# Layer 0's stacked weights folded before tile 0, and half of the next tile's left rows made in the middle of a tile

## The edit

The load of the stacked weights moves from SyncE's queue, behind tile 1's loads, to ScalarE's queue at the start. Their fold (VectorE), rounding (ScalarE) and rest (VectorE) move from tiles 0 and 1 into the stage before tile 0. In a tile, half 0 of the next tile's left rows and the direct rows are made between `round_short` and `round1(1)` instead of behind `round1(2)`. A wait is added to `products_short`, which the earlier left rows make necessary. The spreads of tiles 0 and 1 are as they were.

```diff
--- before.py
+++ after.py
@@ -398,7 +398,6 @@
             sp.dma_start(w1s[:, PAIR + UNIT:, :], w1_blocks[:, 2 * PAIR + UNIT:, :]).then_inc(w1_in[1], 16)
             sp.wait_ge(x_written[1], 32)
             load_x(sp, 1, [1])
-            sp.dma_start(w0_st, w0_stacks).then_inc(w0_stack_in, 16)
             for t in range(2, 4):
                 sp.wait_ge(gathered[t], 16 * GATHERS)
                 for copy in range(2):
@@ -547,6 +546,7 @@
 
             act.dma_start(select_in, selection).then_inc(select_loaded, 16)
             act.dma_start(w0_ab, w0_pairs).then_inc(w0_in, 16)
+            act.dma_start(w0_st, w0_stacks).then_inc(w0_stack_in, 16)
             act.wait_ge(select_loaded, 16)
             for k, n, offset, step in ((UNIT + 1, 1, 0, LEFT0_STEP), (0, UNIT, 0, RIGHTS), (UNIT, 1, HALF, RIGHTS)):
                 nc.scalar.activation(select[:, k:k + n, :], view(select_in, offset, [[1, n], [step, GROUPS], [1, FIELDS]]),
@@ -562,6 +562,8 @@
             round_x(1)
             keep_rights(0, 0)
             round_weights(slice(0, PAIR + UNIT))
+            act.wait_ge(stack_folded, 1)
+            nc.scalar.activation(wp[0:STACK, :, :], w0[0:STACK, KIND_STACK:KINDS, :], ACT.Copy).then_inc(wp_high, 1)
             keep_rights(0, 1)
             keep_left(1)
             keep_rights(1, 0)
@@ -578,16 +580,13 @@
                 if t in SET_AT:
                     round_set(SET_AT.index(t))
                 round_short(t)
+                if t + 1 < TILES:
+                    hidden_out(t + 1, 0)
+                    direct_out(t + 1)
                 round1(1, t)
                 round1(2, t)
                 if t + 1 < TILES:
-                    hidden_out(t + 1, 0)
-                    direct_out(t + 1)
                     hidden_out(t + 1, 1)
-                if t == 0:
-                    act.wait_ge(stack_folded, 1)
-                    nc.scalar.activation(wp[0:STACK, :, :], w0[0:STACK, KIND_STACK:KINDS, :],
-                                         ACT.Copy).then_inc(wp_high, 1)
                 if t:
                     last_out(t - 1)
             last_out(LAST)
@@ -676,6 +675,7 @@
                 hidden, x = operands(SHORT, t, PAIR)
                 if t == 0:
                     dve.wait_ge(rights_kept, 2 * SPREAD)
+                at_least(dve, short_low, t)
                 nc.vector.tensor_tensor(zc, hidden, x, ALU.mult).then_inc(short_made, 1)
 
             def low_short(t):
@@ -714,11 +714,15 @@
             dve.wait_ge(w0_folded, 1)
             nc.vector.tensor_copy(w0[0:FIELDS, 0, :], w0_ab[0:FIELDS, 0, 0, :]).then_inc(w0_folded, 1)
             low_x(0)
+            dve.wait_ge(w0_stack_in, 16)
+            nc.vector.tensor_tensor(w0[:, KIND_STACK:KINDS, :], w0_st[:, 0, :, :], w0_st[:, 1, :, :],
+                                    ALU.add).then_inc(stack_folded, 1)
             products_spread(0, 0)
             low_x(1)
             products_spread(0, 1)
             products_alone(0)
             low_weights(slice(0, PAIR + UNIT))
+            low_stack()
             for h in range(2):
                 products_spread(1, h)
             products_alone(1)
@@ -745,11 +749,6 @@
                 products1(2, t)
                 if t == 0:
                     sum_direct(t)
-                    dve.wait_ge(w0_stack_in, 16)
-                    nc.vector.tensor_tensor(w0[:, KIND_STACK:KINDS, :], w0_st[:, 0, :, :], w0_st[:, 1, :, :],
-                                            ALU.add).then_inc(stack_folded, 1)
-                if t == 1:
-                    low_stack()
             sum_last(LAST - 1)
             low1(1, LAST)
             low1(2, LAST)
```

## What the kernel has to compute

```python
e = stack([tbl_f[ids[:, f]] for f in range(32)], axis=1)       # 1024 x 32 x 64
def _cin(x, weights, biases):
    hidden = x
    for i, (w, b) in enumerate(zip(weights, biases)):          # two layers of 128 outputs
        z = einsum('bhd,bfd->bhfd', hidden, x).reshape(B, hidden.shape[1] * F, D)
        y = relu(einsum('bcd,oc->bod', z, w) + b[None, :, None])
        if i != n_layers - 1:
            hidden, direct = y[:, :64, :], y[:, 64:, :]
        else:
            direct = y
        finals.append(direct)
    return concatenate(finals, axis=1).sum(-1)
h = concatenate([_cin(e, [w0, w1], [b0, b1]), dense_ctx], axis=1)
h = maximum(h @ W_top1 + b_top1, 0.0)
h = maximum(h @ W_top2 + b_top2, 0.0)
y = h @ W_top3
```

## Baseline

| what | value |
|---|---|
| time, median of 3 runs | 315.44 us (315.27 to 315.56) |
| profiled execution: its own time, span of its slowest core | 313.58 us, 311.8 us |
| spans of cores 0 to 3; of cores 4 to 7 | 310.5 to 311.8 us; 300.5 to 304.3 us |
| busy, 100 to 280 us: PE, POOL, DVE, ACT | 173.5, 165.7, 152.9, 139.9 us of 180 |
| granted TensorE clock, 100 to 280 us | 1.00 |
| DMA share, 0 to 13, 13 to 25, 25 to 40 us | 0.59, 0.94, 0.92 |
| `w1l<-z,w1h` 128x1024 on DVE at 33.82 us, POOL idle | 1.23 us |
| `DMA_INDIRECT` on POOL (a gather) | 0.967 us mean, x32 |

### Profiler output for the unedited kernel

One profiled execution on the slowest core, in us unless ns is written; L12 is line 12 of the kernel. 1 busy time (PEld: TensorE's weight loads), 2 busy tenths in 40 slices (PEclk: granted clock), 3 DMA queues, 4 the chain that ended last, 5 costly groups with the idle time before them and its releaser, 6 DMA issues.

```text
span 311.8 us, 3038 instructions; the slowest of 8 cores (300.5 to 311.8 us)
## 1 busy us (share of the span) xinstructions
PE 267.0 (86%) x932; PEld 174.0 (56%) x932; DVE 243.9 (78%) x160; ACT 211.1 (68%) x228; POOL 248.2 (80%) x88
## 2 busy tenths in 40 slices
PE   0492866499999999999999999999999999995986
PEld 0230244157474757484748484857575757574665
DVE  1250899999979797979797979888888979777761
ACT  2253676168687878787877878786868686868612
POOL 5776079289999999999999998989898989898400
PEclk9998799599999999999999999999999999999897
DMA  4799799659029989496947729977577690000000
GB/s 103 143 233 223 188 230 213 130 139 214 14 62 225 243 213 209 119 216 140 210 101 164 168 49 228 234 182 178 125 168 162 153 238 1 0 2 0 0 0 0
DMA packets 22353, 43.82 MB, mean 141 GB/s; under 512 B 13729, under 2 KB 14386, under 8 KB 18498
## 3 DMA queue, kind: packets, MB, share of 16 engines
q1 hardware_dynamic: 20178, 41.26, 58.5%
q0 software_dynamic: 1024, 1.05, 2.2%
q10 hardware_dynamic: 1136, 1.32, 1.7%
HBM read 40.21 MB, written 2.10 MB: 136 GB/s over the span
## 4 chain that ended last, share of the span: by engine, by line
DVE 37%; issue 25%; ACT 21%; PE 8%; POOL 4%; DMA 2%; SPq 2%; DVEq 1%; ACTq 1%
DVE z L691 17%; ACT topA L491 13%; DVE zcl L685 5%; DVE zp L672 5%; DVE topA L679 5%; PE y L790 3%; ACT y L501 3%; POOL zl L311 3%; ACT y L496 2%; ACT zh L508 2%; DMA xrot<-x_rows 2%; DVE z L652 1%; DVE zl L697 1%; DVE wp L619 1%; PE topA L769 1%
## 5 line engine op out<-in xcount | busy, mean ns | idle before, releaser
L311 POOL TENSOR_TENSOR zl<-z,zh 128x2048 fp32r<-128x2048 f32 x46 | 210.7, 4598 | 33.3 <-ACT zh L508 33.0
L508 ACT ACTIVATE zh<-z 128x2048 fp32r<-128x2048 f32 x48 | 92.0, 1916 | 48.8 <-DVE z L691 48.8
L691 DVE TENSOR_TENSOR z<-topA,xrot 128x2048 f32<-128x2048 f32 x48 | 109.3, 2278 | 0.0
L790 PE MATMUL y<-z,w 128*128 128x512 f32 x128 | 64.1, 644 | 20.9 <-issue 13.1
L853 PE MATMUL y<-zh,w1h 128*128 128x512 f32 x192 | 74.8, 390 | 1.8 <-ACT zh L508 1.8
L853 PE MATMUL y<-zh,w1l 128*128 128x512 f32 x192 | 74.8, 390 | 0.0
L491 ACT ACTIVATE topA<-y,cols 32x512 f32<-32x512 f32 (+1 forms) x96 | 62.2, 648 | 4.4 <-issue 2.0
L859 PE MATMUL y<-zl,w1h 128*128 128x512 f32 x192 | 59.2, 430 | 3.5 <-POOL zl L311 3.4
L790 PEld LDWEIGHTS y<-z,w 128*128 128x128 f32 x128 | 24.5, 203 | 52.7 <-issue 52.7
L859 PEld LDWEIGHTS y<-zl,w1h 128*128 128x128 f32 x192 | 35.5, 189 | 20.5 <-issue 7.7
L853 PEld LDWEIGHTS y<-zh,w1h 128*128 128x128 f32 x192 | 36.0, 188 | 10.2 <-issue 2.6
(11 more groups left out here) (62 smaller groups left out, 175.5 us busy)
## 6 DMA issues: line engine op xcount, KB each, us to landing
xrot<-x_rows SPq DMA_DIRECT2D x120, 256.0 KB, 4.7
xoth<-x_rows SPq DMA_DIRECT2D x56, 64.0 KB
x_rows<-rows SPq DMA_DIRECT2D x31, 64.0 KB, 7.4
zps<-zqh SPq DMA_DIRECT2D x12, 64.0 KB, 6.3
z<-in_w ACTq DMA_DIRECT2D x1, 640.0 KB, 4.9
rows<-in_table,table_rows POOLq DMA_INDIRECT x32, 5.6
z<-in_w SPq DMA_DIRECT2D x1, 512.0 KB
xlow<-x_rows SPq DMA_DIRECT2D x8, 64.0 KB, 2.4
```

The costliest lines, as they stand in the source:

```text
L311: nc.gpsimd.tensor_tensor(zl[:, i, :, :], z[:, i, :, :], zh[:, i, :, :].bitcast(F32), ALU.subtract).then_inc(z_low[i], 1)
L508: nc.scalar.activation(zh[:, i, :, :], z[:, i, :, :], ACT.Copy).then_inc(z_high[i], 1)
L691: nc.vector.tensor_tensor(z[:, i, :, :], hidden, x, ALU.mult).then_inc(z_made[i], 1)
L790: nc.tensor.matmul(l0_out(t), w0[:, j, :], z[:, 1, j, :] if t == 1 else z0[:, j, :], start=(j == 0), stop=False)
```

## On the chip

Faster: a run takes 5.8% less time than it did.

The kernel after takes 296.45, 297.31 and 297.52 us; against the kernel before (315.4 us) the ratio is 0.9418, 95% interval 0.9375 to 0.9461, so it is 5.8% faster (about 18.3 us). Two further runs, of 316.62 and 317.67 us, in which cores of one die were granted a clock of 0.88 to 0.91, are left out of that ratio.

The account below looks back on a forecast made before the run. It took VectorE's stalls beside POOL in tiles 0 and 1, then from tile 6 a ScalarE-VectorE chain, as the bounds. 315.4 - 6.5 (stalls) - 7.5 (row order) + 1 (early load) = 302.4 us; predicted 302, 8 in 10 between 297 and 308.

Parts of the forecast that it names:

- two mechanisms: Tiles 0 and 1: VectorE's fold and rest stuck beside POOL's subtractions; from tile 6: a ScalarE-VectorE chain of period 15.87 us.
- The two operations are held up by POOL's long subtractions: Tiles 0 and 1: fold 10.99 us, rest 4.82 us; ahead of tile 0, under 1 us each expected.
- Of the stalls 6.5 us come back, because POOL sets the pace behind them: Until tile 6: POOL's subtractions and gathers make 15.7 us a tile, so some 6.5 us return, not the whole 15.
- The early load costs 1 us at the start: Start of the kernel: the 256 KB moved forward may lose 1 us.
- POOL holds the period near today's up to tile 6; then 15.1 us, set by TensorE: POOL needs 15.7 us a tile until tile 6; then TensorE about 14.9 us, period taken as 15.1 instead of 15.87.
- VectorE's own work, put at 14.3 us a tile: Later tiles: with the left rows made earlier, the chain would need about 14.3 us, VectorE's own work.
- Ten tiles at 0.75 us, 7.5 us: Later tiles: the earlier left rows save 0.75 us in each of ten tiles, 7.5 us.
- The strongest way to be slower: POOL waits in each tile for a later round1(1): Fourteen tiles at 0.9 us, less 8 us slack, early load cancelling the fold's gain: 320 us; slower at all 0.04.

## Afterwards

### Why the prediction was right, and which terms it mis-sized

The 18.3 us have two causes, which add up. The first is that VectorE's fold and rest of the stacked weights no longer wait for POOL's subtractions (10.99 and 4.82 us before, 0.44 and 0.41 after). Moving them gives about 8 us: alone it took the kernel from 314.89 to 306.77 us, and putting the operations back took it from 296.6 (0.9418 of 314.89) to 304.12. The second is the order of the left rows: with half 0 of the next left rows and the direct rows made ahead of round1(1), TensorE sets the pace of the later tiles, 14.93 us a tile instead of 15.87. It gives about 10 us: 314.89 to 304.12 us with the operations still in tiles 0 and 1, and 306.77 to 296.6 with them moved.

The prediction was 302 us, between 297 and 308; 0.9418 of its 315.4 us is 297.0, at the lower edge. Its two mechanisms held. Its sum, 302.4 us, was about 5 us too long, because three of its terms erred in the same direction: 6.5 us for 8.1, 7.5 for about 10, and a loss of 1 us that did not show. The steps one by one:

- **The two operations are held up by POOL's long subtractions.** Held. Moved ahead of tile 0 they took 0.44 and 0.41 us instead of 10.99 and 4.82. With one operand of the fold in PSUM, the fold took 0.40 us in its old place, on four cores wholly inside a subtraction of POOL, and that alone gave a ratio of 0.9681 (306.56 us). With its data loaded early but both operands in SBUF it still took up to 10.98 us. The Trainium skill, "SBUF — State Buffer", section "Who interferes with whom", says that a VectorE instruction with two SBUF inputs contends with a GpSimd instruction that reads SBUF, and one with a single SBUF input does not; the traces agree, 10.98 against 0.40 us.
- **Of the stalls 6.5 us come back, because POOL sets the pace behind them.** The size was a little low: moving the stacked weights alone measured 8.1 us (314.89 - 306.77). That not all of the 15 us returns is right, since a span is set by a chain and not by VectorE's busy time.
- **The early load costs 1 us at the start.** Too high: two kernels with the new order of the rows and the operations in tiles 0 and 1 took 304.12 us with the load early and 303.89 with it late.
- **POOL holds the period near today's up to tile 6; then 15.1 us, set by TensorE.** The bounds were named rightly: the period (from one tile's last output to the next) is 16.0 us in tiles 3 to 5, with POOL busy in 47.13 of 48 us, and 14.93 us in tiles 9 to 13, with TensorE busy in 60.00 of 60 us. One reading was off: VectorE's own work, put at 14.3 us a tile, is 13.5 by its busy time (54.13 us of those 60). As TensorE's is more, nothing hung on it.
- **Ten tiles at 0.75 us, 7.5 us.** This is the term that was mis-sized most; the order was worth about 10 us. Take two kernels that both have the operations moved and differ in the order of the rows alone, and in each a core that begins tile 0 late (VectorE's last product before it starts at 34.59 and 34.17 us). From there to the core's end they take 268.0 us in the old order and 258.6 in the new. Of these 9.4 us, 1.7 lie ahead of tile 0's last output and 1.0 in tiles 1 and 2, where no gain was counted; 0.2 in tiles 3 to 6, 1.9 in tiles 7 and 8, and 4.7 in tiles 9 to 13 (0.94 each). The last two tiles gained nothing. So the later tiles gave about 6.6 us, near the 7.5 counted, and the start gave what was missing. Why the start gained was not looked into further.
- **The strongest way to be slower: POOL waits in each tile for a later round1(1).** It did not happen, although round1(1) comes later than the 0.9 us counted: in one later tile it begins 2.98 us after its product is ready, because half 0 first waits 2.17 us for TensorE. round1(2) then follows back to back (3.71 us for both), and it too begins later than its product is ready, by about 1.5 us. POOL had room for that in the later tiles (busy 55.16 of 60 us, TensorE all 60), and its pauses for ScalarE's rounded products fell from 33.0 to 14.0 us over the span.

What stays open: the cores differ by up to 10 us in when tile 0 begins, in both kernels. VectorE's last spread product of tile 1 began at 22.84 to 33.15 us before and at 23.61 to 34.22 after, on the latest cores behind 6 to 11 us of idle time for which the profile names no wait of the program; no run tested it. As both kernels have such late cores, it does not explain the gain.

### What to carry to other kernels

A short VectorE instruction with both inputs in SBUF, beside long POOL instructions, can cost some 25 times its own length (10.99 us against 0.44), and everything behind it in VectorE's order waits too: put it where POOL only issues transfers, or give it one input in PSUM. Where one engine writes the operand of the next tile at the end of a long list of work, look for the first point at which its buffer is free, and for an idle slot there: 2.0 us of ScalarE moved into a wait let TensorE set the pace. With 8 cores the slowest one counts, so a wait that is long only on some cores is paid in full when the core that ends last is one of them.

### What the runs showed of the hardware that was not expected

- The wait for POOL appears in VectorE's row as duration (10.99 us), with no idle time ahead of it, so VectorE's busy share overstates its work: 243.9 us busy before, 228.7 after, for the same 160 instructions.
- The same fold in the same place took 2.8 us on two cores of the kernel before and 9.35 to 11.00 on the other six, 4.88 or 10.8 to 11.0 with the operations put back; with the order of the rows alone changed it took 4.88 us on seven cores and 0.41 on one. It ends about 0.3 us behind the end of a POOL instruction, but not always of the first one: in the cases near 11 us it let three pass, one right behind the other. It took 4.88 us in the ten cases in which it began up to 0.03 us after a subtraction for which POOL had been idle, and 10.76 to 11.00 us in the nine in which it began 0.2 to 0.4 us ahead of a subtraction that followed a gather without a pause; the single 0.41 us also began 0.41 us ahead of one, and the four that began well inside a subtraction took 2.79, 2.80, 9.35 and 10.22 us. So small differences of timing go with very different waits; by what rule was not settled. The Trainium skill, "SBUF — State Buffer", section "Summary: rules for kernel authors", says that of two such instructions the second to issue blocks until the first finishes; the 4.88 and 2.8 us cases agree, the cases of 9.35 us and more waited longer than that.
- Where the fold got in between two POOL instructions, POOL's next one took 1.48 to 1.50 us instead of 1.27 to 1.31, as if POOL had waited for VectorE in turn; nothing else shows that it did.
- POOL's gathers, whose rows are 0.94 us long, did not hold up the fold: 0.44 us beside one.
